# Cross attention of a two-layer decoder: scores over 32 rows per four heads, a second fold of the row sums on GpSimd, and more filler matmuls

## The edit

Scores: each group of four heads now uses only the 32 partitions on which its keys lie (`rows_of(q)`), in place of all 128, and the mask's matmul likewise takes 32 rows; its stationary operand is one column of the identity repeated 128 times. In the masked attention both mask matmuls of a half come first, then both score matmuls. Row sums: GpSimd folds 39 columns once more to 20, and VectorE sums 20. Fillers: at the end of each cross attention two come ahead of the early logits, two in place of one behind them, and two behind the last transpose.

```diff
         for q in groups_of(half):
-            out = score_banks(c)[:, q, :, :]
-            pe.matmul(out, c.ident16[:, :], c.key_bias[:, j, :].unsqueeze(1).broadcast_to([P, HC, SC]), start=True, stop=False)
-            last = pe.matmul(out, c.xT[:, j * P:(j + 1) * P], c.keys[:, j, q * HC:(q + 1) * HC, :], start=False, stop=True)
+            rows = rows_of(q)
+            pe.matmul(score_banks(c)[:, q, :, :], c.ident16[rows, q * HR:q * HR + 1].broadcast_to([HR, P]),
+                      c.key_bias[rows, j, :].unsqueeze(1).broadcast_to([HR, HC, SC]), start=True, stop=False)
+        for q in groups_of(half):
+            rows = rows_of(q)
+            last = pe.matmul(score_banks(c)[:, q, :, :], c.xT[rows, j * P:(j + 1) * P], c.keys[rows, j, q * HC:(q + 1) * HC, :],
+                             start=False, stop=True)
         last.then_inc(self.scores_done, 1)
...
 FOLD = PAD // 2
+KEPT = (FOLD + 1) // 2
...
+HR = HC * XD
+
+
+def rows_of(q):
+
+    return slice(q * HR, (q + 1) * HR)
...
         for q in range(NC // 2):
-            h = half * XH // 2 + q * HC
-            last = pe.matmul(self.score_banks(j, half)[:, q, :, :], self.qT[:, j * P:(j + 1) * P], c.keys[:, j, h:h + HC, :],
+            h, rows = half * XH // 2 + q * HC, rows_of(half * NC // 2 + q)
+            last = pe.matmul(self.score_banks(j, half)[:, q, :, :], self.qT[rows, j * P:(j + 1) * P], c.keys[rows, j, h:h + HC, :],
                              start=True, stop=True)
...
-            pool.tensor_tensor(folded[:, j % 2, :, :], probs[:, j, :, 0:FOLD], probs[:, j, :, FOLD:PAD], ALU.add)\
-                .then_inc(fold_done, 1)
+            pool.tensor_tensor(folded[:, j % 2, :, :], probs[:, j, :, 0:FOLD], probs[:, j, :, FOLD:PAD], ALU.add)
+            pool.drain()
+            pool.tensor_tensor(folded[:, j % 2, :, 0:FOLD - KEPT], folded[:, j % 2, :, 0:FOLD - KEPT],
+                               folded[:, j % 2, :, KEPT:FOLD], ALU.add).then_inc(fold_done, 1)
...
         def meanwhile():
+            keep_warm(c, pe, bank(6), 2)
             routing.early_logits(pe)
-            keep_warm(c, pe, bank(6), 1)
+            keep_warm(c, pe, bank(6), 2)
 
         keep_warm(c, pe, bank(6), 4)
         turn_rows(c, pe, early_bank, routing.EARLY, meanwhile, y_read=B - 1)
+        keep_warm(c, pe, bank(6), 2)
...
-                summands = folded[:, j % 2, :, :]
+                summands = folded[:, j % 2, :, 0:KEPT]
```

## The program it belongs to

```python
# layer 0; Q, K, V are linear maps of x and of the context, split in 16 heads of 8
qk = einsum('bhqd,bhkd->bhqk', Q, K)
...                                      # temperature t of each head from statistics of qk and its softmax
attn = softmax(qk / (2.0 * t), axis=-1)
out = einsum('bhqk,bhkd->bhqd', attn, V)

# layer 1
energy = einsum('nqhd,nkhd->nhqk', q, k)
energy = where(mask == 0, -1e20, energy)
attn = softmax(energy / sqrt(128), axis=3)
out = einsum('nhqk,nkhd->nqhd', attn, v)
```

## Where the time went without the edit

| | before |
|---|---|
| median of 3 runs | 288.81 us |
| profiled execution: its own time | 288.55 us |
| profiled execution: span of the slowest core (core 5) | 287.0 us |
| spans of the eight cores | 279.0 to 287.0 us |
| mean granted TensorE clock, core 5 / core 6 (span 279.3 us) | 0.960 / 0.998 |
| TensorE busy, core 5 | 253.3 us (88%) |
| VectorE busy | 206.9 us (72%) |
| ScalarE busy | 154.6 us (54%) |
| GpSimd busy | 118.6 us (41%) |
| four fillers in a row at the second seam | 1.03 us |

### Its profile

How to read it: one execution, slowest core, us unless ns; L and a number is a source line. 1 busy time by engine, 2 the same in 40 slices (tenths; PEclk the granted TensorE clock), 3 DMA queues, 4 the chain that set the end, 5 groups by cost and what they waited for, 6 DMA issues and landing times. The chain is left out here.

```text
span 287.0 us, 4721 instructions; the slowest of 8 cores (279.0 to 287.0 us)
## 1 busy us (share of the span) xinstructions
PE 253.3 (88%) x1666; PEld 176.7 (62%) x1666; DVE 206.9 (72%) x389; ACT 154.6 (54%) x297; POOL 118.6 (41%) x120
## 2 busy tenths in 40 slices
PE   7879999987876887989989999799988979899992
PEld 3666878666742355854766777578866766445461
DVE  0564877779589689654865999889978976556754
ACT  2445565643558249713559896987204663454420
POOL 9022232312259174141312689768814222131331
PEclk9997999999999999986997999799999999799998
DMA  6998100000000000000002526000000000000001
GB/s 155 292 331 269 31 0 3 0 2 0 0 1 2 0 0 3 2 0 2 0 2 82 226 63 242 0 0 3 1 0 0 2 0 2 0 3 0 0 0 37
DMA packets 5894, 12.63 MB, mean 44 GB/s; under 512 B 1744, under 2 KB 3440, under 8 KB 5744
## 3 DMA queue, kind: packets, MB, share of 16 engines
q1 hardware_dynamic: 5872, 12.34, 13.6%
HBM read 11.73 MB, written 0.29 MB: 42 GB/s over the span
## 5 line engine op out<-in xcount | busy, mean ns | idle before, releaser
L1556 POOL TENSOR_TENSOR m_state<-m_state,m_c_wide 128x512 f32<-128x512 f32 x30 | 37.3, 1273 | 8.5 <-DVE m_state L1885 5.4
L1885 DVE TENSOR_TENSOR_SCAN m_state<-m_decay,psum 128x1024 f32<-128x1024 f32 x16 | 36.3, 2281 | 2.8 <-PE psum L1663 1.8
L259 POOL TENSOR_TENSOR probs<-probs,row_inv 128x512 f32<-128x512 f32 x16 | 16.5, 1044 | 48.1 <-DVE row_inv L496 48.0
L1699 PE MATMUL psum<-m_state,w_constants 128*128 128x256 f32 x128 | 32.3, 397 | 0.4 <-DVE m_state L1556 0.4
L101 POOL TENSOR_TENSOR rstd<-var_eps,minus_half 128x1 f32<-128x1 f32 (+1 forms) x18 | 11.0, 610 | 42.2 <-DVE var_eps L94 42.2
L1699 PEld LDWEIGHTS psum<-m_state,w_constants 128*128 128x128 f32 x128 | 24.2, 198 | 4.8 <-DVE m_state L1556 0.8
L66 PE MATMUL psum<-zeros 128*128 128x512 bf16 x89 | 24.2, 400 | 3.1 <-POOL zeros L251 1.3
L1788 ACT ACTIVATE m_decay<-m_delta,m_minus_a 128x254 f32<-128x254 f32 (+1 forms) x56 | 24.8, 524 | 2.9 <-DVE m_state L1885 2.8
L419 ACT ACTIVATE probs<-probs 128x512 f32<-128x512 f32 x16 | 10.1, 630 | 19.6 <-DVE probs L487 19.5
L1041 ACT ACTIVATE x_probsT<-psum 77x512 f32<-77x512 f32 x32 | 17.1, 590 | 3.7 <-PE psum L940 3.7
L940 PE MATMUL psum<-w_constants,x_probs 128*77 128x128 f32 x128 | 17.2, 278 | 1.5 <-ACT x_probs L1032 0.8
(11 more groups left out here) (280 smaller groups left out, 605.8 us busy)
## 6 DMA issues: line engine op xcount, KB each, us to landing
m_c_wide<-m_c_scratch SPq DMA_DIRECT2D x8, 512.0 KB, 5.7
w_gated<-in_gated SPq DMA_DIRECT2D x1, 1936.0 KB, 21.4
w_mamba<-in_mamba SPq DMA_DIRECT2D x1, 1013.0 KB, 17.1
w_cross<-in_cross SPq DMA_DIRECT2D x1, 519.5 KB, 9.6
w_experts<-in_experts SPq DMA_DIRECT2D x1, 516.0 KB, 13.5
w_queries<-in_queries SPq DMA_DIRECT2D x2, 256.0 KB, 4.7
w_keys<-in_keys SPq DMA_DIRECT2D x2, 256.0 KB, 5.1
w_values<-in_values SPq DMA_DIRECT2D x1, 512.0 KB, 7.0
```

Of the source, the lines that this page charges most:

```text
L259: pool.tensor_tensor(probs[:, q % 4, :, :], probs[:, q % 4, :, :], row_inv[:, q % 4, :].unsqueeze(2).broadcast_to([P, 4, P]), ALU.mult).th ...
L1556: engine.tensor_tensor(part, part, rows, ALU.mult).then_inc(done, 1)
L1699: last = pe.matmul(sum_of(h, unit.block), c.w["ident"], columns, start=False, stop=(k > LAST - 2 * TD and half == 1 and i == len(some) - 1 ...
L1885: dve.tensor_tensor_scan(state[:, k % R, :], decay[:, k % R, :], drive_banks(k), 0.0, ALU.mult, ALU.add).then_inc(scanned, 1)
```

## Forecast, written ahead of the run

TensorE and VectorE were taken as about equally full in the masked attention, VectorE's own work setting the pace once matmuls overlap. Gains 2.1 + 0.8 + 0.9 - 0.4 + 0.6 = 4.0 us gave 284.8 us, range 280.5 to 289.0.

## Measured

Change in run time: +2.9%.

The changed kernel took 296.71 us (median of 4 runs), the kernel before 288.54 us beside it: a ratio of 1.0292 with a 95% interval of 1.0199 to 1.0385, so it is 2.9% slower, clear of the noise, though the interval just reaches below 2%. The ratios in this document leave out runs in which one die was slower at a lower clock or which took over 1.5% more than the kernel's fastest; where cores lose the clock by the kernel's own doing that also drops runs of its own kind (9 of the 12 with narrowed scores alone), so medians of all runs are given beside them.

The account below looks back on a forecast made before the run.

Parts of the forecast that it names:

- Narrowed matmuls run side by side, and 2.1 us of VectorE's waiting goes away: Masked cross attention: a half's two matmuls overlap, 15.4 us fall to about 8, of which VectorE's 2.1 us waiting counts.
- 0.8 us more in the causal stage: Causal stage, where TensorE is full but alternates with VectorE: overlapping narrowed matmuls gain an estimated 0.8 us more.
- The clock is untouched by it: Cross attentions: the sum held no loss for TensorE's clock falling because the matmuls were narrowed.
- the strongest way to the other side: Masked attention or behind it: less array work drops the clock; with later folds 5 us beyond gains, about 290 us; chance 0.07.
- The second fold fits in GpSimd's idle time and costs 0.4 us in the tempered attention, in waiting: Both attentions: fold takes about 0.8 us of idle GpSimd time; the tempered attention, awaiting it, may lose 0.4 us.
- The second fold saves 0.9 us in the masked attention: Masked attention: VectorE's sum shrinks by about 0.3 us, three times, so 0.9 us counts.
- The fillers cost nothing and keep the clock, 0.6 us: Seams: fillers sit in waits of 0.57 us at no cost and may keep the clock, counted as 0.6 us.

## Review

### Why the prediction was wrong

The prediction said 284.8 us, 1.4% faster; the kernel took 296.71 us, 2.9% slower. The main cause of the outcome is TensorE's clock. With only the score and mask matmuls narrowed (and the fillers kept), the ratio to the kernel before went from 0.9858 to 1.0082, and with only the second fold from 0.9858 to 1.0018; in both, TensorE dropped to half clock in stretches where it had run at full: with the narrowing it stayed at half clock while it was busy throughout, with the fold it fell behind a gap of 3 us in which it waited. In the changed kernel the mask matmuls spanned 23.0 us in place of 17.7, and the tempered attention's rest 46.5 us in place of 40.9.

- **Narrowed matmuls run side by side, and 2.1 us of VectorE's waiting goes away.** Right as a mechanism and nearly so in size: with narrowed scores alone, on the two cores that kept the clock in the masked attention, the score and mask matmuls were busy for 7.9 us in place of 15.4 and VectorE waited 0.8 us for them in place of 2.1. The mask matmuls spanned 16.0 us in place of 17.7, and those cores ended at 278.3 and 278.1 us, below the 279.0 us of the quickest core before.
- **0.8 us more in the causal stage.** About right: the first to the last tempered score matmul took 22.3 us in place of 23.3.
- **The clock is untouched by it.** This step failed. It was named only as the strongest way to the other side, at about 290 us, and counted in the sum as nothing; the chance of over 2% slower was put at 0.07. The price was too low as well: a fall inside the masked attention took 7 us on a core (23.1 against 16.0 us), more than the whole expected gain, and all eight cores of the changed kernel fell. On the slowest one the clock stayed down behind the attention too, for 5 us more (20.0 against 14.8 us to the last logits). The time of a run is that of its slowest core, so it is enough that one falls. The mechanism named was less work on the array, and that is what the runs showed. With scores and mask over 64 rows, where nothing ran side by side and TensorE was as busy as over 128 rows (4.71 of 6 us at the start of the masked attention), the clock still fell on four of eight cores and the kernel took 298.08 us; with fillers over all 128 rows ahead of the matmuls narrowed to 32, six of eight cores kept 1.00 there. The Trainium skill (TensorE: Matmul & The Clock Gate, What's actually happening) states two levels, 1.2 and 2.4 GHz, and a gate that goes by how busy TensorE has been recently. The trace agrees on the levels, 0.50 and 1.00 here. It does not agree on the rule: a TensorE that the profile shows busy for 18 us of 18 stayed at 0.50, so busy time alone does not decide the clock here, and the measurement stands.
- **The second fold fits in GpSimd's idle time and costs 0.4 us in the tempered attention, in waiting.** This failed as well, in the kind of cost and in its size. The fold's own length was estimated well where VectorE did not disturb it: 0.84 us against 0.8, but 1.21 us beside the scalings. And while it ran, VectorE ran slower: six scalings took 9.68 us in place of 7.71, and the copy of the first inverse behind them 1.43 in place of 0.33. With one fold as before and a second addition that nobody reads or waits for, the scalings took the same 9.68 us. VectorE's delay left TensorE waiting for 3.3 us in place of 0.5, and then it went on at half clock. That made 4.9 us with the second fold alone (45.9 against 41.0 us). The profile before had the warning: the same scaling, in the tempered attention, took 0.79 us when GpSimd was idle and 1.8 to 2.1 us beside a GpSimd operation. The Trainium skill (SBUF — State Buffer, Who interferes with whom) says that a VectorE operation with two inputs in SBUF contends with a GpSimd operation that reads SBUF. The trace agrees: the scaling has two such inputs.
- **The second fold saves 0.9 us in the masked attention.** Too high. VectorE's sum did fall from 793 to 475 ns, but with the second fold over scores on 128 rows the stage only shortened by 0.4 us (0.1 between the mask matmuls, 0.3 behind them).
- **The fillers cost nothing and keep the clock, 0.6 us.** Right in direction and too small: alone they gave 1.4%, about 4 us (283.63 us). They held the clock at 1.00 behind the second seam, where it had been 0.79 on the slowest core; that is worth the 0.6 us (39.8 in place of 40.4 us to the end). More came from behind the first seam, which the prediction did not price: in the profiled executions the slowest core had taken 86.7 us from the last logits there to the first mask matmul, and with the fillers no core took over 83.4. The other two parts of the change outweighed this gain.

By ratios the parts nearly add up: -1.4% for the fillers, +1.6% for the fold (1.0018 / 0.9858) and +2.3% for the narrowing (1.0082 / 0.9858) make +2.5%, and +2.9% was measured. The +2.3% is the least certain term: by the medians of all runs (293.12 against 283.63 us) it is 3.3%. What stays open: how many rows suffice, whether the mask or the score matmuls weigh more, and why some cores fall and others don't under the same instructions.

### What to carry to other kernels

- Before narrowing a matmul to fewer rows, price its stage at half clock: here 1.7 us gained at full clock stood against 5.4 us lost on a core that fell (17.7, 16.0 and 23.1 us). Full-array matmuls that look wasteful may be what holds the clock, and a full clock is no sign of room to spare: before the change all eight cores were at 1.00 at 80 to 90 and at 220 to 230 us, where it then fell on all eight.
- An engine's idle time isn't free if its work slows another one. Look in the trace for the same instruction at two durations, and at what ran beside the longer one.
- Try the harmless part of a change by itself: the fillers alone were worth 1.4%, and the bundle hid them.

### What the hardware showed that was not expected

- Half clock can last while TensorE is busy throughout: it was busy for 6.00 of 6.00 us in three stretches on end at a clock of 0.50, where most of its work was transposes, value products on 32 columns, and scores over 32 rows. With fillers over 128 rows mixed in, one core that had shown 0.50 at 212 to 218 us was at 1.00 at 224 to 230 us, still inside the masked attention.
- The same instructions with the same busy time can end at either clock. Over 64 rows, every core was busy for 4.71 us in the 6 us around its first mask matmul; core 1 kept 1.00, and core 0 was at 0.50 from the next stretch on. Their mask matmuls spanned 17.6 and 29.6 us.
- At half clock, 64 rows one behind the other (29.6 us) cost 6.5 us more than 32 rows side by side (23.1 us): at full clock the difference was 1.6 us (17.6 and 16.0), so running side by side was worth most where the clock was low.
